# Two matrices read twice: absolute sums in chunks during the state-space steps, with the steps reordered

### Which function is being tuned?

```python
def _ternary_quant(w):
    s = jnp.mean(jnp.abs(w))
    wq = jnp.round(jnp.tanh(w / (s + EPS))) * jnp.arctanh(s)
    return w + jax.lax.stop_gradient(wq - w)

def _linear_bit(x, w, g):
    xq = _act_quant(_rmsnorm(x, g))
    wq = _ternary_quant(w)
    return jnp.einsum('bsd,od->bso', xq, wq)

swish = jax.nn.silu(_linear_bit(x, w1, g1))
x_v = _linear_bit(x, w2, g2)
h = swish * x_v
return _linear_bit(h, w3, g3)

h = _L0_tok_ref(x, L0_tok_log_dt, L0_tok_log_w_real, L0_tok_w_imag, 512)
h = _layernorm(h + _L0_attn_ref(h, ...), axis=-1)
h = _layernorm(h + _L0_ffn_ref(h, ...), axis=-1)
```

### What was edited?

The first two matrices are each read once more, in eight chunks of 128 x 1024 float32 (0.5 MB), into three rotating buffers during the state-space phase; ScalarE sums their absolute values there (two chunks after step 1, two after step 2, three after step 5, four after step 6, five at the end), and one small matmul and one inversion serve both matrices. The slot's own loads of both stay, and only the third matrix is still summed from the slot, its first two quarters at the end of the pass of channel 0. The Tanh pieces of the first two matrices all move to the attention's opening and the head of the first pass, and their rounding follows. The chunk buffers later hold the key sums and the context factors; some scratch tiles of the state-space phase now lie in other tiles or in PSUM. In that phase the second conjugates move to step 1, the scale chain to step 2, the last coefficients to steps 2 and 3, and the splits of the attention weights one or more steps later; the early query projection is issued ahead of the last steps' matmuls.

```diff
+    def stream(self, sp, n):
+        w, i = divmod(n, self.CHUNKS)
+        buffer = n % self.BUFFERS
+        if n >= self.BUFFERS:
+            sp.wait_ge(self.summed, n - self.BUFFERS + 1)
+        rows, half = slice(i // 2 * P, i // 2 * P + P), slice(i % 2 * (HID // 2), (i % 2 + 1) * (HID // 2))
+        sp.dma_start(self.chunk[buffer], self.io[self.NAMES[w]][rows, half]).then_inc(self.streamed[buffer], 16)
+    def sum_streamed(self, act, n):
+        buffer = n % self.BUFFERS
+        act.wait_ge(self.streamed[buffer], 16 * (n // self.BUFFERS + 1))
+        act.activation(self.chunk[buffer], self.chunk[buffer], ACT.Abs, accum_out=self.sums[:, n:n + 1]).then_inc(self.summed, 1)
...
-        if w != 1 and i:
-            act.wait_ge(self.summed, self.QUARTERS * w + i)
-        act.activation(self.out(w, i if w == 1 else 0), self.piece(i), ACT.Abs,
-                       accum_out=self.sums[:, self.QUARTERS * w + i:self.QUARTERS * w + i + 1]).then_inc(self.summed, 1)
-    def sum_partitions(self, pe, w):
-        pe.wait_ge(self.summed, self.QUARTERS * (w + 1))
-        cols = slice(self.QUARTERS * w, self.QUARTERS * (w + 1))
+        if i:
+            act.wait_ge(self.summed, self.CHUNKS * w + i)
+        n = self.CHUNKS * w + i
+        act.activation(self.out(w, 0), self.piece(i), ACT.Abs, accum_out=self.sums[:, n:n + 1]).then_inc(self.summed, 1)
+    def sum_partitions(self, pe, streamed):
+        cols = slice(0, self.CHUNKS * self.STREAMED) if streamed else slice(self.CHUNKS * self.STREAMED, self.CHUNKS * self.STREAMED + self.QUARTERS)
+        pe.wait_ge(self.summed, cols.stop)
...
-    def invert(self, dve, w):
-        n = 3 * w
-        dve.wait_ge(self.totalled, w + 1)
-        dve.tensor_reduce(self.total[:, w:w + 1], self.totals[:, self.QUARTERS * w:self.QUARTERS * (w + 1)], AX.X, ALU.add).then_inc(self.chain, 1)
+    def invert(self, dve, streamed):
+        w, n = (slice(0, self.STREAMED), 0) if streamed else (slice(self.STREAMED, 3), 3)
+        each = self.CHUNKS if streamed else self.QUARTERS
+        cols = slice(self.CHUNKS * w.start, self.CHUNKS * w.start + each * (w.stop - w.start))
+        dve.wait_ge(self.totalled, 1 + (not streamed))
+        dve.tensor_reduce(self.total[:, w], self.totals[:, cols].rearrange("p (w i) -> p w i", i=each), AX.X, ALU.add).then_inc(self.chain, 1)
...
-        dve.tensor_scalar(self.mean[:, w:w + 1], self.total[:, w:w + 1], 1.0 / (HID * D), None, ALU.mult).then_inc(self.chain, 1)
+        dve.tensor_scalar(self.mean[:, w], self.total[:, w], 1.0 / (HID * D), None, ALU.mult).then_inc(self.chain, 1)
...
-        dve.tensor_scalar(self.inv[:, w:w + 1], self.mean[:, w:w + 1], 1e-8, None, ALU.add).then_inc(self.chain, 1)
+        dve.tensor_scalar(self.inv[:, w], self.mean[:, w], 1e-8, None, ALU.add).then_inc(self.chain, 1)
...
-        dve.reciprocal(self.inv[:, w:w + 1], self.inv[:, w:w + 1]).then_inc(self.inverted, 1)
+        dve.reciprocal(self.inv[:, w], self.inv[:, w]).then_inc(self.inverted, w.stop - w.start)
...
+        act.wait_ge(self.loaded[i], 16 * (w + 1))
...
-    def scale_again(self, dve):
+    def scale_again(self, dve, scratch):
...
+        norm, bits = scratch[:, 0:2], scratch[:, 2:4].bitcast(I32)
...
-        L(ts(self.norm[:], self.norm[:], 1e-15, None, ALU.max))
-        L(ts(self.bits[:], self.norm[:].bitcast(I32), 0x7F800000, None, ALU.bitwise_and))
-        L(ts(self.fld[:], self.bits[:], -1.0, (254 + 13) * 2.0 ** 23, ALU.mult, ALU.add))
+        L(ts(norm, self.norm[:], 1e-15, None, ALU.max))
+        L(ts(bits, norm.bitcast(I32), 0x7F800000, None, ALU.bitwise_and))
+        L(ts(self.fld[:], bits, -1.0, (254 + 13) * 2.0 ** 23, ALU.mult, ALU.add))
...
         dt_b = dt_b.rearrange("p (t h) -> p t h", t=TT)
-        t2b = sb("t2b", [P, T2])
         fp, c1, c2, over_f, over_e = slices(spare, [S * NF, S * B, S * B, S * NF, S * NF])
...
         c1, c2 = (x.rearrange("p (h c) -> p h c", c=B) for x in (c1, c2))
-        l1, l2 = sb("l1", [P, HG, NW - 1, B]), sb("l2", [P, HG, NW - 1, B])
+        t2b = spare[:, 0:T2]
+        l1, l2 = (x[:, 0:HG * (NW - 1) * B].rearrange("p (h w c) -> p h w c", h=HG, c=B) for x in
+                  (attn.lnb_b[:].rearrange("p k q -> p (k q)"), small[:, 0:2 * S]))
         ev = va
...
             first = len(moves) if k else 0
-            for g in {0: (0,), 2: (1,), 4: (2,), 5: (3,)}.get(k, ()):
+            for g in {0: (0,), 2: (1,), 3: (2,), 4: (3,)}.get(k, ()):
                 moves += coefficients_swapped(g)
...
                 projection.load(sp, io, ident16)
+                for n in range(weights.BUFFERS):
+                    weights.stream(sp, n)
                 for i in range(2):
...
-                for i in range(weights.QUARTERS):
+                for n in range(weights.BUFFERS, 7):
+                    weights.stream(sp, n)
+                for i, behind in enumerate((range(7, 8), range(8, 10), range(10, 13), range(13, 16))):
                     for k in attn.under(weights.Q, i):
...
                     weights.load(sp, 0, i)
+                    for n in behind:
+                        weights.stream(sp, n)
...
                         pe.wait_ge(s_dup_out, outs(coefs_out[3]))
+                    if k == 5:
+                        projection.transpose(pe, EARLY_X, 0, 0)
+                    if k == 6:
+                        attn.wait_high(pe, 3)
+                        for i in range(KD):
+                            pe.wait_ge(attn.lo[i], 1)
+                        pe.wait_ge(projection.ring_free[0], 1)
+                        projection.query_or_key(pe, EARLY_Q, 0)
                     pe.wait_ge(s_r, k + 1)
...
                     ins.then_inc(s_mm, 1)
-                    if k == 5:
-                        projection.transpose(pe, EARLY_X, 0, 0)
-                    if k == 6:
-                        attn.wait_high(pe, 3)
-                        for i in range(KD):
-                            pe.wait_ge(attn.lo[i], 1)
-                        pe.wait_ge(projection.ring_free[0], 1)
-                        projection.query_or_key(pe, EARLY_Q, 0)
-                pe.wait_ge(s_r, STEPS)
-                weights.sum_partitions(pe, 0)
+                weights.sum_partitions(pe, True)
                 projection.query_or_key(pe, EARLY_K, 1)
...
                         quadruple()
-                    for i in {2: (1, 0), 3: (2, 3, KD)}.get(k, ()):
+                    for n in {1: range(0, 2), 2: range(2, 4), 5: range(4, 7), 6: range(7, 11)}.get(k, ()):
+                        weights.sum_streamed(act, n)
+                    for i in {2: (1, 0), 3: (2, 3), 4: (KD,)}.get(k, ()):
                         attn.high(act, i, i in (0, KD))
-                    for i in {5: (0, 1), 6: (2,)}.get(k, ()):
-                        weights.sum_abs(act, 0, i)
-                    if k == 6:
+                    if k == 4:
                         projection.high(act, EARLY_X, 0)
-                weights.sum_abs(act, 0, 3)
                 attn.scale_value_bias(act)
+                for n in range(11, weights.STREAMED * weights.CHUNKS):
+                    weights.sum_streamed(act, n)
...
                     pool.wait_ge(s_dup_out, outs(coefs_out[k // 2]))
+                    if k == 1:
+                        pool.wait_ge(s_spread, 2 * 4 * 16)
                     tt(t2[b], gb[:, h, :].unsqueeze(2).to_broadcast(tshape), f_im[:, h, Y].unsqueeze(3).to_broadcast(tshape), ALU.mult).then_inc(s_t2, 1)
...
                         attn.take_root(pool)
-                    if k == 3:
+                    if k in (2, 3):
+                        coefficients(pool, L, k)
+                    if k == 4:
                         attn.low(pool, 0)
-                        coefficients(pool, L, 2)
-                        coefficients(pool, L, 3)
-                    if k == 4:
+                        first_norm.inverse_deviation(pool, 0, 0)
+                    if k == 6:
                         attn.low(pool, KD)
-                    if k == 5:
-                        first_norm.inverse_deviation(pool, 0, 0)
                 first_norm.inverse_deviation(pool, 0, 1)
...
                 angles(3)
+                dve.wait_ge(attn.bias_done, 1)
                 coefficients(dve, L, 0)
...
                         coefficients(dve, L, 1)
-                        attn.scale_again(dve)
-                    if k == 2:
-                        attn.low_of_scaled(dve, 1)
                         dve.wait_ge(s_quad, 4)
...
                         conjugates(tt, ts, L, 1).then_inc(s_c, 1)
-                        attn.low_of_scaled(dve, 2)
+                    if k == 2:
+                        dve.wait_ge(s_c, 2)
+                        attn.scale_again(dve, pair[:, Q2:Q2 + 4])
                     if k == 3:
-                        attn.low_of_scaled(dve, 3)
+                        attn.low_of_scaled(dve, 1)
                     if k == 4:
...
                         first_norm.statistics(dve, 0, 0)
```

(70 more changed lines are left out.)

### What does the profiler show before the change?

One profiled execution on the slowest core, in us unless ns is written; L12 is line 12 of the kernel. 1 busy time (PEld: TensorE's weight loads), 2 busy tenths in 40 slices (PEclk: granted clock), 3 DMA queues, 4 the chain that ended last, 5 costly groups with the idle time before them and its releaser, 6 DMA issues. The chain is left out here.

```text
span 288.4 us, 5414 instructions; the slowest of 8 cores (284.5 to 288.4 us)
## 1 busy us (share of the span) xinstructions
PE 192.3 (67%) x2062; PEld 99.7 (35%) x2062; DVE 223.1 (77%) x363; ACT 183.5 (64%) x252; POOL 182.2 (63%) x329
## 2 busy tenths in 40 slices
PE   0295246125658679869587978459398766969872
PEld 0142125113444325545133544225134223334430
DVE  3699998999564736989686867997676798895983
ACT  2978574675077077792589988377346788485830
POOL 2588997739992153377677987787844756462610
PEclk9998557756655959999955999958869999998997
DMA  6983040047040000824501655700000000000001
GB/s 148 297 301 134 31 167 5 0 148 258 38 148 5 0 20 0 220 74 143 148 2 55 214 171 180 185 2 0 0 3 0 1 0 2 0 24 14 1 36 74
DMA packets 7514, 23.42 MB, mean 81 GB/s; under 512 B 1584, under 2 KB 1584, under 8 KB 6320
## 3 DMA queue, kind: packets, MB, share of 16 engines
q1 hardware_dynamic: 7488, 23.08, 25.7%
HBM read 19.67 MB, written 1.05 MB: 72 GB/s over the span
## 5 line engine op out<-in xcount | busy, mean ns | idle before, releaser
L1967 PE MATMUL ps<-w,wi_hi 128*128 128x512 f16 x128 | 29.6, 379 | 5.4 <-DVE f_vb L2089 2.3
L601 PE MATMUL ps<-w 128*32 128x32 f32 x512 | 14.2, 236 | 25.9 <-DVE w L857 16.2
L1910 POOL TENSOR_TENSOR f_u3b<-f_vb,wi_hi 128x512 f32<-128x512 f32 x15 | 19.2, 1289 | 16.0 <-ACT f_q3b L1987 10.4
L164 ACT ACTIVATE slot<-slot,w_inv 128x2048 f32<-128x2048 f32 x12 | 23.7, 2004 | 4.7 <-DVE w_inv L160 4.7
L601 PEld LDWEIGHTS ps<-w 128*32 128x32 f32 x512 | 13.2, 148 | 31.1 <-DVE w L857 16.5
L324 PE MATMUL ps<-wi_hi,xT_hi 128*128 128x512 f16 x48 | 20.2, 420 | 2.7 <-DVE xT_lo L371 2.7
L142 ACT ACTIVATE w<-slot 128x2048 f16<-128x2048 f32 x8 | 15.2, 1908 | 8.9 <-DMA slot<-L_ffn_w 8.8
L325 PE MATMUL ps<-wi_lo,xT_hi 128*128 128x512 f16 x48 | 20.2, 421 | 0.0
L1967 PEld LDWEIGHTS ps<-w,wi_hi 128*128 128x128 f16 x128 | 11.8, 98 | 21.6 <-DVE f_vb L2089 4.3
L1449 DVE TENSOR_REDUCE mneg<-ps 128x4 f16<-128x1024 f32 x16 | 18.8, 1215 | 0.5 <-PE ps L1193 0.5
L1460 DVE RECIPROCAL cf<-ps 128x256 f32<-128x256 f32 x8 | 14.0, 1754 | 4.8 <-PE ps L1243 3.0
(11 more groups left out here) (307 smaller groups left out, 649.6 us busy)
## 6 DMA issues: line engine op xcount, KB each, us to landing
slot<-L_ffn_w SPq DMA_DIRECT2D x12, 1024.0 KB, 5.8
slot<-L_attn_W_in SPq DMA_DIRECT2D x4, 768.0 KB, 11.0
f_re<-w SPq DMA_DIRECT2D x4, 288.0 KB, 2.7
f_im<-w SPq DMA_DIRECT2D x4, 288.0 KB, 2.9
slot<-L_attn_W_out SPq DMA_DIRECT2D x1, 1024.0 KB, 15.0
wi_hi<-L_ffn_g SPq DMA_DIRECT2D x1, 1024.0 KB, 12.7
out<-X SPq DMA_DIRECT2D x4, 256.0 KB, 2.1
small<-s4d_c SPq DMA_DIRECT2D x1, 512.0 KB, 6.0
```

The lines of the kernel that those rows point to most:

```text
L164: act.activation(self.piece(i), self.piece(i), ACT.Tanh, scale=self.inv[:, w:w + 1]).then_inc(self.squashed, 1)
L601: ins = pe.matmul(ps[QUADRANT * e:QUADRANT * (e + 1), bank, col + lo:col + NY * NB], r1[:, b, hh].rearrange("p u v -> p (u v)"), src[:, hh ...
L1910: pool.tensor_tensor(u3[:, cols], v[:, cols], g3[:, cols], ALU.mult).then_inc(K["f_u3"], 1)
L1967: ins = pe.matmul(ps[:, 2 * i + j % 2, :], qT[:, t, i, k, :], wT[:, k, 512 * j:512 * j + 512], start=(k == 0), stop=(k == KD - 1))
```

### How long did it take before?

| | before |
|---|---|
| median of 3 runs, us | 292.27 (292.03 to 294.6) |
| the profiled execution's own time, us | 290.18 |
| its span (slowest core, core 0), us | 288.4 |
| spans of the 8 cores, us | 284.5 to 288.4 |
| mean granted TensorE clock of core 0 | 0.825 |
| PE / DVE busy, us | 192.3 / 223.1 |
| ACT / POOL busy, us | 183.5 / 182.2 |
| DMA moved, MB | 23.42 |
| busiest slice of DMA traffic, GB/s | 301 |

### Did it help?

Slower: a run takes 4.6% more time than it did.

The changed kernel took 307.01 us (median of 4 runs, 304.07 to 307.46) against 293.08 us for the kernel before beside it: 1.046 times as long, with an interval of 1.034 to 1.058. Two later measurements gave 1.044 (1.040 to 1.048) and 1.042 (1.033 to 1.051). The forecast was 286 us. Times in us are medians over all runs, and ratios go by the fast runs alone, those in which no die of the chip lagged at a lower clock, so a ratio can differ a little from the quotient of two medians.

What follows compares the result with a forecast made beforehand. It took the second matrix's late sum to hold the first attention pass's head, with TensorE and VectorE nearly as busy as ScalarE in the pass. Sum: 292.3 - 3 - 4 - 5 + 6 = 286.3 us; predicted 286, between 279 and 293.

Steps and rivals of the forecast that it cites:

- About 3 us: Head of the first attention pass: both scales ready long before, so the wait for the second matrix's sum goes, about 3 us.
- 4 us: First attention pass: four Tanh pieces move into ScalarE's earlier waits; half of 8 us counted as gained, 4 us.
- 5 us: State-space stage: earlier conjugates remove VectorE's 5.65 us wait for a GpSimd power and a 1.54 us two-column operation: 5 us gained.
- About 17 us: State-space stage: ScalarE sums sixteen chunks instead of four quarters, about 17 us instead of 8.
- That takes back the 5 us and perhaps 1 more: State-space end: last 5 MB leave at 79 us at 300 GB/s, chunk fifteen lands near 96 us; 6 us lost.
- The other side named: Streamed chunks at 200 GB/s, ScalarE's copies stall, key projection 8 us later, attention gains 3 us: 297 us; slower 0.13.

### Why was the prediction wrong?

The cause of the outcome: the new sums had to wait for the transfers of their chunks. The chunks stopped going out between 56 and 75.5 us, because ScalarE's next sum, which frees a buffer, was placed behind step 5; then they shared one queue with the 4 MB of the slot loads. The last chunk was summed at 108.7 us, VectorE stood idle for 14.9 us, and the state-space phase ended 13.6 to 15.0 us later than before. With the transfers of the last nine chunks left out, and every sum still taken, the phase ended at 95.7 us and the kernel took 281.32 us, 0.966 of the kernel before. With the same bytes and sums in another order (slot loads behind all chunks, sums spread over steps 3 to 6) the phase ended at 100.4 us and the kernel took 287.07 us, 0.989 (0.983 to 0.995). So the second reading of 8 MB and ScalarE's doubled summing do not by themselves make the kernel slower; the order did. The bytes are not free: 4.7 us of the phase remain between 100.4 and 95.7 us, where the forecast had put 6.

Point by point, as the forecast of 286 us put it:

- "About 3 us" at the head of the first attention pass, where the second matrix's sum was the last wait. On one chip this stretch went from 44.8 to 43.1 us: 1.7 us. The wait for the scale is gone, but the exponentials then waited for TensorE's scores (0.76 us there, 1.56 us in the first profile at the lower clock), and the last Tanh piece for its quarter's load.
- "4 us" of the 8 us of Tanh pieces taken out of the first pass. It went from 27.6 to 25.7 us: 1.9 us. ScalarE's busy time fell from 25.9 to 18.6 us there, while TensorE was busy for 22.2 of 27.6 us before and 21.3 of 26.7 after; the pass was nearly as much TensorE's as ScalarE's. Both terms had the right sign and about half the size.
- "5 us" from the reordered state-space steps. This held: without the late transfers the phase ended at 95.7 us against 100.6 to 100.9 us, VectorE's 5.65 us wait for GpSimd's power is 0.45 us, and the two-column operation of 1.54 us takes 0.17 us.
- "About 17 us" of summing on ScalarE instead of 8. The sixteen sums took 16.8 us, so the size was right, although sixteen halves of the 1.91 us row come to 15.3. It was not the cost: with all sums taken and the late transfers left out the kernel was faster than before.
- "That takes back the 5 us and perhaps 1 more", by a last chunk that lands near 96 us. This is the step that failed: the term was 6 us and measured 18.5 to 20.2 us (from 95.7 us to 114.2, 115.1 and 115.9 us in three profiles). The amount, the way out and the rate were wrong: the estimate let 5 MB leave at 79 us in one go at 300 GB/s. But at 75.5 us nine chunks (4.5 MB) and three slot loads (3 MB) were still to be issued, the last six chunks each had to wait for one of three buffers, so the last went out at 102 us, and from 76 to 109 us the mean rate was 240 GB/s (290 in the fullest 11 us, 183 in the first 10). The last chunk's sum started at 107.6 us where the estimate had the chunk land near 96. How much of these 12 us is amount, buffers and rate each was not separated. With 1.7, 1.9, 5 and 20 us in its places the forecast's sum gives 303.7 us; the changed kernel on the chip with the higher clock took 304.31, and 302.04 in the execution that showed 0.92.
- The other side named, with chunks landing at 200 GB/s, the copies of the last step stalled behind them and a time of 297 us, described the stall that came, with too small a price, and over 1% slower was given a chance of 0.13. Its condition was a low bandwidth. The measured 240 GB/s lies between the two rates, but what made the difference was the pause and the queue's order, as the reordered kernel with the same bytes shows (phase end 100.4 us). Both can be read from the diff: sums 4 to 6 are placed at step 5, and chunk 7 needs the buffer that sum 4 frees.

One part of the first measured 307.01 us is not the change's doing. In the first two measurements of the changed kernel the clock granted from the phase's end to the first exponential was 0.74 to 0.76, and its gain behind the phase did not show (186.5 us against the 187.0 us of the kernel before, profiled at 0.92). Beside the second of them the kernel before was slower too (294.7 us) and showed mean clocks of 0.75 to 0.79 on many cores. On one chip at 0.92 the two kernels have 182.5 and 187.0 us. So the first two profiles, of before and of after, are compared across a difference in clock. The ratios to the kernel run beside it hardly moved (1.046, 1.044 and 1.042), so the clock does not explain the loss. What made some chips grant less was not tested.

### What carries over to other kernels?

When work is to be streamed through a few buffers beside other work, put its releases into the timetable first: for each chunk, which instruction frees its buffer, when that instruction comes up in its engine's queue, and what stands ahead of the chunk in the issuing queue. A pause in the releases is paid for later, and loads that nobody waits for yet belong behind those that somebody does. Before a wait on data is put ahead of other work in an in-order engine, ask who waits for that other work. And where profiles of two kernels differ in granted clock, measure them on one chip before the clock is put down to either.

### What did the runs show of the hardware that was not expected?

Ahead of the first exponential, where the lower clock was granted (0.81 from 149 to 153 us), the matmuls of a dense row of 512 columns start every 0.26 us (timeline of TensorE, changed kernel, first profile); where the higher one was (0.99 from 147 to 151 us), every 0.215 us (changed kernel, on one chip with the kernel before):

```profile
151.12 0.44 PE L345 MATMUL ps<-wi_hi,xT_hi 128*128 128x512 f16 x1
...
151.38 0.44 PE L346 MATMUL ps<-wi_lo,xT_hi 128*128 128x512 f16 x1
```

```profile
149.63 0.38 PE L345 MATMUL ps<-wi_hi,xT_hi 128*128 128x512 f16 x1
149.85 0.38 PE L346 MATMUL ps<-wi_lo,xT_hi 128*128 128x512 f16 x1
```

TensorE is busy through both stretches. It is not the fall to 1.2 GHz either: behind the 9.65 us wait for the last sum, at a granted 0.50, the same matmuls start every 0.43 us. The Trainium skill (TensorE: Matmul & The Clock Gate, Part 1: The HAM clock gate) tells of a peak-current limiter at 13/16 of full speed when three cores of a die run dense matmuls; 0.215 over 0.26 is 0.82, which agrees in size. The condition does not decide it here: all 8 cores run the same code in both measurements, and on the chip with 0.215 us seven of the 8 were granted 1.00 from 146 to 151 us with TensorE busy for at least 4.66 of the 5 us. No run here shows what drew it on some chips and not on others.

In the changed kernel a 1 MB slot load took 10.4 us in the median from issue to landing between 60 and 116 us, and a chunk of 0.5 MB 8.5 us; the median for slot loads in the kernel before was 5.8 us, and four slot loads issued within 3.6 us, in the kernel whose slot loads were moved behind all chunks, took 16.0 us. So the same bytes took nearly twice to nearly three times as long to land where transfers stood behind each other. In this stream that time counts in full, since a chunk leaves only when an earlier one has landed and been summed.
